# Weighing the values in a causal attention: four column tiles against three full-width matmuls in split precision

## The chip, the cores and the metric

The kernel runs on one NeuronCore of a Trainium2 chip, as one program. The metric is the device time of one execution in microseconds. Three runs of the kernel before took 1425.13, 1425.35 and 1425.63 us, median 1425.35. The engines are TensorE (PE in the rows, PEld for its weight loads), VectorE (DVE), ScalarE (ACT), GpSimd (POOL) and SyncE (SP), which issues DMAs.

## The reference

The input is 16 sequences of 128 tokens with 256 features, and a context of the same shape. Two layers follow, each an attention and a feed-forward part. The change lies in the attention of the second layer, with 32 heads of 8 dimensions in 8 groups; the four heads of a group share keys and values:

```python
q = (Q @ w_q.T).reshape(B, S, G, HG, HD)
k = (K @ w_k.T).reshape(B, S, G, HD)
v = (V @ w_v.T).reshape(B, S, G, HD)
scores = jnp.einsum('bnghd,bmgd->bnghm', q, k) / scale
scores = jnp.where(pad, NEG_INF, scores)
scores = jnp.where(causal, scores, NEG_INF)
attn = jax.nn.softmax(scores, axis=-1)
out = jnp.einsum('bnghm,bmgd->bnghd', attn, v).reshape(B, S, D)
return out @ w_o.T + b_o
```

The line with `attn, v` is what the change computes in another way. Behind this attention comes a feed-forward part with 8 experts, where each token goes to the one with the largest logit. So the values must keep nearly the precision of fp32 up to the logits.

## The kernel before

The kernel is five instruction streams, one for each engine, written out by hand. Each waits on semaphores that the others raise, and each runs strictly in the order in which it is written. Stages follow one another: attention of layer one (with FP8 rounding), its feed-forward part, attention of layer two, experts.

The attention of layer two works through 64 items, four for each of the 16 sequences. An item `i` is two groups of one sequence, so eight heads. Its work is spread over a loop in `n`, and every engine takes in step `n` a part of several items:

- TensorE computes the raw scores of item `n` (L1514 adds the mask, L1519 the products) into `PA`, and VectorE takes their maxima (L1746). The raw scores of the next item wait for them, as `PA` is the only buffer.
- TensorE computes the scores of item `n-8` again, turned, keys on the partitions, and shifted by the maxima (L1548). The maxima of a sequence have come by a turn on TensorE (L1533), a copy on ScalarE (L1680) and a DMA (L1466).
- ScalarE takes the exponential of item `n-8` (L1687) into `P1`, and GpSimd clears the part above the diagonal in place (L1868).
- TensorE weighs the values of item `n-11` (L1560).
- ScalarE copies the weighed values of two items out (L1695), TensorE turns them (L1578), and VectorE divides them by the sum of the weights (L1755, L1760).
- Once a sequence the result is turned (L1585), copied (L1701), projected (L1595) and added to the residual (L1765). For the next layer rows are normalised (L1779), turned (L1609) and their logits computed (L1617), L1779 in a few steps only.

`P1` holds 128 keys by 1024: the eight heads by 128 queries. In the weighing the stationary operand is a tile of 32 columns, of which nine are used: the 8 dimensions of the value and a one, which gives the sum of the weights. The zeros around them are written once (L1794), the values by GpSimd for each sequence (L1858). For each of four slots one matmul streams 256 columns, two heads, in fp32, and writes its own 32 partitions of `OT`:

```python
for x_ in range(4):
    t = pe.matmul(OT[u % 2][32 * x_:32 * x_ + 32, 256 * e:256 * e + 256], V1[b % 2][:, g0 + x_ // 2, :],
                  of_slots(P1[i % 4])[:, x_], start=True, stop=True)
```

A pair of items, `u`, fills one bank. A plain fp32 matmul stands in the trace as two records. In the steps from 11 to 63 all parts are at work; from 64 on there are no raw scores, and the last weighing is in step 74.

Of the kernel before, what the change touches and what calls it, by code (L numbers as in the profile page):

```python
# [22 lines left out]
G = 8  # L23
N = G * NB
# [41 lines left out]
def build(nc, x, xctxT, maskT, maskrow, small, wqT, wqxT, wkT, wvT, wkvT, smooth, wprojT, gateT, upT, downT, downs,  # L66
# [3 lines left out]
    with ctx:  # L70
# [1317 lines left out]
        WO = sb("WO", [128, 2, H])  # L1388
        V1 = [sb(f"V1{i}", [128, G, 32]) for i in range(2)]
        fill2 = sb("fill2", [128, 1024])  # L1390
        AO = [sb(f"AO{i}", [128, H]) for i in range(2)]
        AOT = sb("AOT", [128, 2, 128])
        rl = sb("rl", [128, 2, 8])
        WG = sb("WG", [128, 2, E])
        fill0 = sb("fill0", [128, 736])
        OTS = [sb(f"OTS{i}", [128, 512]) for i in range(2)]
        fill3 = sb("fill3", [128, 3072])
        P1 = [sb(f"P1{i}", [128, 1024]) for i in range(4)]
        fill1 = sb("fill1", [128, 768])
        Q6 = sb("Q6", [128, 4, 16, 512], BF16)  # L1400
# [16 lines left out]

        s_vpz, s_vp, s_xb = (sem(n) for n in ("vpz", "vp", "xb"))

# [29 lines left out]

        def of_slots(p1):  # L1450

            return p1[:].rearrange("p (h x n) -> p x h n", h=2, n=128)

# [97 lines left out]
        def pe_weigh_1(pe, i):  # L1551
            b, g0, tok_ = heads_at(i)
            u, e = divmod(i, 2)
            if i % 4 == 0:
                pe.wait_ge(s_vp, b + 1)
            if u >= 2 and e == 0:
                pe.wait_ge(s_rt, N + u - 1)
            pe.wait_ge(s_sel, i + 1)
            for x_ in range(4):
                t = pe.matmul(OT[u % 2][32 * x_:32 * x_ + 32, 256 * e:256 * e + 256], V1[b % 2][:, g0 + x_ // 2, :],  # L1560
                              of_slots(P1[i % 4])[:, x_], start=True, stop=True)
            t.then_inc(s_LO, 1)

        def pe_turn_1(pe, u):
            b = u // 2
            pe.wait_ge(s_rt, N + u + 1)
            if u % 2 == 0:
                pe.wait_ge(s_mte, min(b + 3, NB))
                if b:
                    pe.wait_ge(s_oe, b)  # L1570
            if u % 2 and b:
                pe.wait_ge(s_add, N + b)
            if u % 2 and b >= 5:
                pe.wait_ge(s_xt, min(b - 4, 8))
            for j in range(4):
                e, half = divmod(j, 2)
                o = 256 * half + 128 * e
                t = pe.transpose(TR[u % 2][:, o:o + 128], OTS[u % 2][:, 128 * j:128 * j + 128], identf[:])  # L1578
            t.then_inc(s_T2, 1)
# [102 lines left out]
        def act_expo_1(a, i):  # L1682
# [4 lines left out]
            a.activation(P1[i % 4][:], STB, ACT.Exp, bias=mcf[:, b:b + 1], scale=SC1).then_inc(s_ex, 1)  # L1687

        def act_evac_out(a, u):
            a.wait_ge(s_LO, N + 2 * u + 2)  # L1690
            if u == 0:
                a.wait_ge(s_ql, 8)
            if u >= 2:
                a.wait_ge(s_T2, N + u - 1)
            a.activation(OTS[u % 2][:], OT[u % 2][:], ACT.Copy).then_inc(s_rt, 1)  # L1695
# [12 lines left out]
        def act_attention_1(a):  # L1708
# [3 lines left out]
            for n in range(8, LAST):  # L1712
# [28 lines left out]
        def dve_maximum_1(v, i):  # L1741
            b, d = divmod(i, 4)
            v.wait_ge(s_S, N + i + 1)
            if d == 0 and b >= 2:
                v.wait_ge(s_mt, b - 1)
            v.tensor_reduce(mxb[b % 2][:].rearrange("p (h a) -> p h a", h=2)[:, :, 4 * d:4 * d + 4],  # L1746
                            PA[:].rearrange("p (h a m) -> p h a m", h=2, m=128), AX, ALU.max).then_inc(s_mx, 1)

        def dve_normalise(v, u):
            b, hb = divmod(u, 2)  # L1750
            t4 = TR[u % 2][:].rearrange("p (h y c) -> p h y c", h=2, c=32)
# [7 lines left out]
            o = AO[b % 2][:, 128 * hb:128 * hb + 128].rearrange("p (y h d) -> p h y d", y=8, h=2)  # L1759
            v.tensor_tensor(o, t4[:, :, :, 0:8], rl[:].unsqueeze(3).broadcast_to([128, 2, 8, 8]), ALU.mult).then_inc(s_y0, 1)  # L1760

# [90 lines left out]
        def pool_values(p, b):  # L1852
# [568 lines left out]
```

## Time and profile before

| | us |
|---|---|
| median of three runs | 1425.35 |
| the profiled execution | 1425.13 |
| its span | 1423.4 |
| TensorE busy | 1302.0 (91%) |
| VectorE busy | 1091.0 (77%) |
| ScalarE busy | 952.1 (67%) |
| GpSimd busy | 749.1 (53%) |
| weighing matmuls L1560, first and last start | 1109.9, 1291.6 |

Busy shares are over the whole span, of which the attention of layer two is the part from about 1060 to 1300. A busy TensorE is not one at its peak: records of matmuls that overlap are merged, and the granted clock (PEclk, 1.00 is full) differs by stretch. The times of rows count from the start of the span. In a row of the timeline, what stands in brackets is idle time before the row's start and what ended it.

### The profile page before, as it was taken

Reading aid. Unit: us, or ns where it says so; the run is one execution under the profiler, and the core shown is the slowest. Engines: PE = TensorE matmul, PEld = TensorE weight load, DVE = VectorE, ACT = ScalarE, POOL = GpSimd, SP = SyncE. Lnnn points to the kernel's source line nnn. Section 1 sums busy time; section 2 is a strip of 40 time slices with the busy share of each in tenths; the row PEclk is TensorE's granted clock in tenths of the full one; section 3 lists DMA queues with packets and bytes.
Section 4 is the critical chain, followed back from the end, with each engine's and each line's share of the span. In section 5 each row is a group of like instructions: output and inputs, shape, how many; then the busy total and the mean of one; then the engine's idle time right before and its main releaser. Section 6 shows DMA issues by size and latency. Waiting matters only on the chain.

```text
span 1423.4 us, 29539 instructions
## 1 busy us (share of the span) xinstructions
PE 1302.0 (91%) x11516; PEld 1111.9 (78%) x11516; DVE 1091.0 (77%) x2141; ACT 952.1 (67%) x2110; POOL 749.1 (53%) x698
## 2 busy tenths in 40 slices
PE   1587999999999999999999999889998788996998
PEld 1577999999999999999999999767775333444998
DVE  7999888889889889889888888965345555656464
ACT  5897777877877877877887777653222454564675
POOL 5668557556557556656656643330001444453675
PEclk9699999999999999999999999999999898997899
DMA  3201010000000000000100100033544341106562
GB/s 112 60 9 30 17 23 17 16 24 16 17 23 16 24 16 16 29 11 17 31 9 16 57 2 2 16 123 51 73 73 63 69 54 46 46 2 220 181 237 96
DMA packets 59978, 69.76 MB, mean 49 GB/s; under 512 B 6811, under 2 KB 52091, under 8 KB 59712
## 3 DMA queue, kind: packets, MB, share of 16 engines
q1 hardware_dynamic: 56720, 58.64, 16.9%
q0 software_dynamic: 2944, 9.19, 1.8%
q8 instruction: 92, 1.51, 0.5%
q14 instruction: 46, 0.38, 0.1%
q10 hardware_dynamic: 176, 0.04, 0.0%
HBM read 55.56 MB, written 12.34 MB: 48 GB/s over the span
## 4 chain that ended last, share of the span: by engine, by line
PE 66%; DVE 16%; POOL 6%; DMA 4%; issue 4%; ACT 2%; SPq 1%; POOLq 0%; ACTq 0%; DVEq 0%
PE PC L453 7%; PE SS L419 6%; PE PO L435 5%; PE PA L387 4%; PE B L399 4%; PE PA L364 3%; PE B L1079 3%; PE PA L366 3%; PE PO L1063 2%; POOL WR L816 2%; DVE QN L700 2%; PE SS L2056 2%; PE B L2056 2%; PE B L2073 2%; PE PC L2073 2%
## 5 line engine op out<-in xcount | busy, mean ns | idle before, releaser
L873 POOL TENSOR_TENSOR RB<-YS,M 128x512 bf16<-128x512 f32 x128 | 163.5, 1277 | 254.4 <-DVE YS L726 254.4
L548 ACT ACTIVATE QT<-B,sm 128x256 f32<-128x256 f32 x256 | 131.1, 565 | 166.8 <-PE B L399 166.8
L419 PE MATMUL SS<-QT,KT 128*128 128x256 f32 x512 | 154.7, 397 | 9.4 <-DVE mx L681 9.0
L364 PE MATMUL PA<-WH,XQ 128*128 128x256 f32 x512 | 141.1, 307 | 20.9 <-POOL XQ L804 14.9
L869 POOL TENSOR_TENSOR yy<-vv,half 128x12 f32<-128x12 f32 x64 | 146.9, 2296 | 5.3
L366 PE MATMUL PA<-WL,XQ 128*128 128x256 f32 x512 | 130.3, 287 | 0.0
L1687 ACT ACTIVATE P<-PO,mcf 128x1024 f32<-128x1024 f32 x64 | 71.3, 1114 | 86.3 <-PE PO L1548 86.2
L700 DVE TENSOR_TENSOR QN<-QN,yy 128x512 f32<-128x512 f32 x128 | 122.5, 957 | 2.0 <-POOL yy L869 2.0
L1868 POOL TENSOR_SCALAR_AFFINE_SELECT P<-P 128x1024 f32<-128x1024 f32 x64 | 70.1, 1096 | 100.2 <-ACT P L1687 100.2
L681 DVE TENSOR_REDUCE mx<-SS 128x4 bf16<-128x512 f32 x128 | 88.1, 688 | 44.3 <-PE SS L411 44.2
L693 DVE TENSOR_REDUCE vv<-SQ 128x6 f32<-128x768 f32 x128 | 120.6, 943 | 0.0
L364 PEld LDWEIGHTS PA<-WH,XQ 128*128 128x128 f32 x512 | 98.9, 193 | 22.0 <-issue 15.2
L387 PE MATMUL PA<-W,XB 128*128 128x128 bf16 x1536 | 110.2, 223 | 3.4 <-POOL XB L804 3.4
L399 PE MATMUL B<-identf,QN 128*128 128x128 f32 x768 | 105.8, 274 | 6.2 <-ACT LNT L496 6.2
L1746 DVE TENSOR_REDUCE mxb<-PA 128x8 bf16<-128x1024 f32 x64 | 78.2, 1223 | 42.0 <-PE PA L1519 42.0
L551 ACT ACTIVATE KT<-B,sm 128x128 f32<-128x128 f32 x256 | 103.7, 464 | 0.0
L435 PE MATMUL PO<-V,PPP 128*128 128x129 f32 x512 | 100.0, 277 | 3.5 <-DVE Y L714 3.5
L435 PE MATMUL PO<-VR,PPP 128*128 128x129 f32 x512 | 99.5, 276 | 0.0
L366 PEld LDWEIGHTS PA<-WL,XQ 128*128 128x128 f32 x512 | 99.5, 194 | 0.0
L453 PE MATMUL PC<-PH,RT 128*128 128x256 f32 x512 | 92.7, 304 | 2.8 <-ACT RT L569 2.3
L387 PEld LDWEIGHTS PA<-W,XB 128*128 128x128 bf16 x1536 | 88.1, 99 | 9.2 <-issue 3.7
L399 PEld LDWEIGHTS B<-identf,QN 128*128 128x128 f32 x768 | 88.9, 143 | 6.7 <-issue 6.7
(335 smaller groups left out, 4083.3 us busy)
## 6 DMA issues: line engine op xcount, KB each, us to landing
W<-in_w SPq DMA_DIRECT2D x16, 1024.0 KB
Q<-qsc SPq DMA_DIRECT2D x48, 128.0 KB
WR<-in_wprojT SPq DMA_DIRECT2D x16, 256.0 KB, 3.0
K<-ksc SPq DMA_DIRECT2D x12, 256.0 KB
qsc<-T POOLq DMA_DIRECT2D x8, 384.0 KB, 3.0
X<-in_x SPq DMA_DIRECT2D x4, 512.0 KB, 7.8
CR<-in_xctxT SPq DMA_DIRECT2D x8, 256.0 KB, 3.0
RSM<-rsm_d SPq DMA_DIRECT2D x16, 128.0 KB, 4.3
```

Of the source, the lines that this page charges most:

```text
L364: pe.matmul(PA[:, 256 * k:256 * k + 256], XQ[:, k, c, bs], wh[:, c, 256 * k:256 * k + 256], start=c == 0, stop=False)
L366: t = pe.matmul(PA[:, 256 * k:256 * k + 256], XQ[:, k, c, bs], wl[:, c, 256 * k:256 * k + 256], start=False, stop=c == 1)
L387: t = pe.matmul(PA[:, 768 + 128 * k:896 + 128 * k], XB[:, k, c, bs], wb[:, c, part, 128 * k:128 * k + 128], start=c == 0 and part == 0, st ...
L399: t = pe.transpose(dst, QN[i % 4][:, 128 * h:128 * h + 128], identf[:])
L419: pe.matmul(SS[:, 256 * z:256 * z + 256], k[:, 128 * z:128 * z + 128], q[:, 256 * z:256 * z + 256], start=True, stop=False)
L435: t = pe.matmul(PO[:, z, 129 * j:129 * j + 129], p[:, 128 * h:128 * h + 128], v[j][:, 1 - z, :], start=True, stop=True)
L453: t = pe.matmul(PC[:, 0:256], RT[:, 128 * h:128 * h + 128], w[:, h, :], start=n == 0 and h == 0, stop=n == 1 and h == 3)
L548: a.activation(QT[i % 2][:, o:o + 256], B1[:, o:o + 256], ACT.Identity, bias=col(n + "b"), scale=col(n + "w"))
L693: v.tensor_reduce(w_[:, 6 * h:6 * h + 6], SQ[:].rearrange("p (h d) -> p h d", d=128), AX, ALU.add).then_inc(s_red, 1)
L700: v.tensor_tensor(q[:, 0:4], q[:, 0:4], y[:, 6 * h:6 * h + 4].unsqueeze(2).broadcast_to([128, 4, 128]), ALU.mult).then_inc(s_mul, 1)
L869: p.tensor_tensor(yy[j % 2][:], v_, half[:], ALU.pow).then_inc(s_rstd, 1)
L873: p.tensor_tensor(RB[i % 2][:], YS[:], M[:], ALU.subtract).then_inc(s_rb, 1)
```

## The change

The two groups of an item are now treated apart, and each matmul uses all 128 columns of the array.

- The first group of an item (`parity(..., 0)`, 512 columns of `P1`) is split in two: a high part, rounded to fp32r by a copy on ScalarE (`act_upper`), and the rest, by a subtraction, half of it on VectorE (`dve_lower`) and half on GpSimd (`pool_lower`). The values of that group are split as well: high parts in nine columns and low parts in the nine beside them, in the same tile `VE`. Two fp32r matmuls stream the high and the low part through it.
- The second group stays in plain fp32: one matmul of 512 columns through `VO`.
- All six matmuls of a pair of items add up in one bank. Columns of `VE` and `VO` that belong to another slot are zero.
- After the turn VectorE adds the products of the low values to those of the high ones before it divides: normalising has four operations in place of two.
- GpSimd writes the values of a sequence with three operations in place of one. The tiles are cleared with four operations of 512 columns in place of two of 256.
- New tiles `PH1`, `PL1` (three each), `VE`, `VO` lie where `fill2`, `fill3` and parts of other fillers lay.

```diff
-            for x_ in range(4):
-                t = pe.matmul(OT[u % 2][32 * x_:32 * x_ + 32, 256 * e:256 * e + 256], V1[b % 2][:, g0 + x_ // 2, :],
-                              of_slots(P1[i % 4])[:, x_], start=True, stop=True)
-            t.then_inc(s_LO, 1)
+            pe.wait_ge(s_lo1, i + 1)
+            pe.wait_ge(s_lo2, i + 1)
+            e = g0 // 2
+            pe.matmul(OT[u % 2][:], VE[b % 2][:, e, :], PH1[i % 3][:], start=i % 2 == 0, stop=False)
+            pe.matmul(OT[u % 2][:], VE[b % 2][:, e, :], PL1[i % 3][:], start=False, stop=False)
+            pe.matmul(OT[u % 2][:], VO[b % 2][:, e, :], parity(P1[i % 4], 1), start=False, stop=i % 2 == 1).then_inc(s_LO, 1)
...
+        def act_upper(a, i):
+            a.wait_ge(s_sel, i + 1)
+            if i >= 3:
+                a.wait_ge(s_LO, N + i - 2)
+            a.activation(PH1[i % 3][:], parity(P1[i % 4], 0), ACT.Copy).then_inc(s_up1, 1)
...
+                if 0 <= n - 9 < N1:
+                    act_upper(a, n - 9)
...
+        def dve_lower(v, i):
+
+            v.wait_ge(s_up1, i + 1)
+            v.tensor_tensor(PL1[i % 3][:, 0, :], P1[i % 4][:, 0:256], PH1[i % 3][:, 0, :], ALU.subtract).then_inc(s_lo1, 1)
...
-            v.reciprocal(rl[:], t4[:, :, :, 8]).then_inc(*vs.up())
+            v.tensor_copy(low[:], t4[:, :, ::2, 9:17]).then_inc(*vs.up())
+            v.reciprocal(rl[:], t4[:, :, :, 8])
+            v.wait_ge(*vs.at())
+            v.tensor_tensor(t4[:, :, ::2, 0:8], t4[:, :, ::2, 0:8], low[:], ALU.add).then_inc(*vs.up())
...
+                if 0 <= n - 10 < N1:
+                    dve_lower(v, n - 10)
...
-            p.tensor_copy(V1[b % 2][:, :, 0:9], VS[:, b]).then_inc(s_vp, 1)
+            ve, vo = (VS[:, b].rearrange("p (a k z) c -> p a k z c", a=2, z=2)[:, :, :, z] for z in range(2))
+            hi, lo = (in_slots(VE[b % 2], o) for o in (0, 9))
+            p.tensor_copy(hi, ve).then_inc(s_vp, 1)
+            p.tensor_copy(in_slots(VO[b % 2], 32), vo).then_inc(s_vp, 1)
+            p.wait_ge(s_vp, 3 * b + 1)
+            p.tensor_tensor(lo, ve, hi, ALU.subtract).then_inc(s_vp, 1)
...
+        def pool_lower(p, i):
+            p.wait_ge(s_up1, i + 1)
+            p.tensor_tensor(PL1[i % 3][:, 1, :], P1[i % 4][:, 512:768], PH1[i % 3][:, 1, :], ALU.subtract).then_inc(s_lo2, 1)
...
+                if 0 <= n - 9 < N1:
+                    pool_lower(p, n - 9)
```

The order on TensorE, from the output projection of one sequence (L1595, after it L1603) through the next step, before:

```order
L1595 MATMUL PC<-WO,AOT 128x256 x2
L1578 MATMUL SS<-identf,OTS 128x128 x4
L1514 MATMUL PA<-MS,identb 128x512 x2
L1519 MATMUL PA<-K,Q 128x128 x8
L1548 MATMUL PO<-Q,K 128x256 x4
L1560 MATMUL B<-P,V 32x256 x4
```

and in the changed kernel (`PE` and `PL` are the high and low part of `P1`):

```order
L1603 MATMUL PC<-WO,AOT 128x256 x2
L1586 MATMUL SS<-identf,OTS 128x128 x4
L1521 MATMUL PA<-MS,identb 128x512 x2
L1526 MATMUL PA<-K,Q 128x128 x8
L1555 MATMUL PO<-Q,K 128x256 x4
L1568 MATMUL B<-PE,VE 128x512
L1569 MATMUL B<-PL,VE 128x512
L1570 MATMUL B<-P,VO 128x512
```

Only the last entry has changed: four matmuls became three, of four times the width and twice the length.

The order on VectorE, from the maxima of one step to those of the step with the residual, before:

```order
L1746 TENSOR_REDUCE mxb<-PA 128x2x4 x2
L1755 RECIPROCAL rl<-SS 128x16
L1760 TENSOR_TENSOR AO<-SS,rl 128x2x8x8
L1765 SCALAR_TENSOR_TENSOR X<-PC,th,X 128x256
L1746 TENSOR_REDUCE mxb<-PA 128x2x4 x2
```

and in the changed kernel:

```order
L1762 TENSOR_REDUCE mxb<-PA 128x2x4
L1768 TENSOR_TENSOR PL<-P,PE 128x256
L1776 COPY low<-SS 128x64
L1777 RECIPROCAL rl<-SS 128x16
L1779 TENSOR_TENSOR SS<-SS,low 128x8x8
L1784 TENSOR_TENSOR AO<-SS,rl 128x4x4x8
L1789 SCALAR_TENSOR_TENSOR X<-PC,th,X 128x256
L1762 TENSOR_REDUCE mxb<-PA 128x2x4
```

Three operations are new between one reduction of the maxima and the next, the subtraction ahead of all of them.

## Rows read from the trace of the kernel before

**Rows 1.** Stretches: window, length, engines' busy time, PEclk, DMA share, GB/s

```profile
1100.00:1130.00 30.00, 25.46 (x220) 10.31 (x218) 15.68 (x20) 16.22 (x23) 15.12 (x18) 0.84 0.30 57
...
1190.00:1220.00 30.00, 26.01 (x222) 12.30 (x222) 14.96 (x28) 12.44 (x18) 10.84 (x19) 0.81 0.04 12
...
1250.00:1270.00 20.00, 19.01 (x205) 9.35 (x202) 12.09 (x18) 12.44 (x18) 9.72 (x12) 1.00 0.01 2
1270.00:1292.00 22.00, 20.14 (x205) 10.44 (x203) 10.24 (x32) 15.44 (x24) 14.43 (x17) 1.00 0.18 58
```

**Rows 2.** Waits of PE from 1109 to 1270: total us, times, longest

```profile
PE PA L1514 <- DVE mxb L1746: 10.5, 15, 3.4
PE SS L1585 <- ACT MT L1680: 5.9, 10, 0.9
PE PC L1595 <- DMA WG<-in_wgate: 2.5, 1, 2.5
PE PO L1548 <- DMA Q<-MT: 2.1, 2, 1.3
```

**Rows 3.** Timeline of a cycle: start, length, engine, line, operation

```profile
1256.51 0.59 PE L1514 MATMUL PA<-MS,identb 128*128 128x512 bf16 x2
...
1257.68 0.64 PE L1560 MATMUL B<-P,V 128*32 128x256 f32 x8
...
1258.25 1.13 PE L1595 MATMUL PC<-WO,AOT 128*128 128x256 f32 x4
...
1259.66 0.59 PE L1514 MATMUL PA<-MS,identb 128*128 128x512 bf16 x2
1259.86 0.26 DVE L1755 RECIPROCAL rl<-SS 128x16 f32<-128x16 f32 x1 [1.16 <-PE SS L1578]
...
1260.36 0.48 DVE L1765 SCALAR_TENSOR_TENSOR X<-PC,th,X 128x256 f32<-128x256 f32 x1
...
1260.75 1.22 DVE L1746 TENSOR_REDUCE mxb<-PA 128x8 bf16<-128x1024 f32 x1
...
1262.02 0.60 PE L1514 MATMUL PA<-MS,identb 128*128 128x512 bf16 x2 [0.18 <-DVE mxb L1746]
...
1263.78 0.66 PE L1578 MATMUL PC<-identf,OTS 128*128 128x128 f32 x4
...
1264.28 0.60 PE L1514 MATMUL PA<-MS,identb 128*128 128x512 bf16 x2
...
1265.58 1.11 ACT L1687 ACTIVATE P<-PO,mcf 128x1024 f32<-128x1024 f32 x1 [1.15 <-PE PO L1548]
...
1266.06 0.61 PE L1617 MATMUL PC<-WG,ZX 128*128 128x8 f32 x4
...
1266.99 0.41 PE L1585 MATMUL SS<-identf,AO 128*128 128x128 f32 x2 [0.32 <-ACT MT L1680]
...
1267.23 0.38 PE L1514 MATMUL PA<-MS,identb 128*128 128x512 bf16 x1
```

**Rows 4.** The weighing matmuls L1560: count, ns min/median/max, first and last start

```profile
L1560 PE MATMUL B<-P,V x512: 378/403/637, 1109.9 to 1291.6; 128*32 128x256 f32 x171
```

**Rows 5.** Timeline, feed-forward stage: fp32r matmuls of 512 columns in a row

```profile
957.38 0.40 PE L1063 MATMUL SS<-XH,GL 128*128 128x512 f32 x1
...
957.61 0.40 PE L1063 MATMUL SS<-XL,GH 128*128 128x512 f32 x1
```

**Rows 6.** Chain of work: two fp32 512-column matmuls; weighing at half clock

```profile
1107.17 1.72 PE PC L1142 x4
...
1174.49 1.01 PE B L1560 x8
```

**Rows 7.** Single lines: count, ns min/median/max, first, last start

```profile
L514 ACT ACTIVATE CH<-CR x8: 613/631/776, 6.3 to 125.4; 128x512 fp32r<-128x512 f32 x8
...
L1863 POOL TENSOR_TENSOR X<-X,BO x16: 717/728/892, 1101.7 to 1283.5; 128x256 f32<-128x256 f32 x16
...
L1760 DVE TENSOR_TENSOR AO<-SS,rl x16: 291/292/292, 1121.7 to 1297.2; 128x128 f32<-128x128 f32 x16
```

More of the change, by code:

```diff
@@ L1388, in build @@
         WO = sb("WO", [128, 2, H])
-        V1 = [sb(f"V1{i}", [128, G, 32]) for i in range(2)]
-        fill2 = sb("fill2", [128, 1024])
+        VE = [sb(f"VE{i}", [128, 4, 128], FR) for i in range(2)]
+        VO0 = sb("VO0", [128, 4, 128])
         AO = [sb(f"AO{i}", [128, H]) for i in range(2)]
         AOT = sb("AOT", [128, 2, 128])
-        rl = sb("rl", [128, 2, 8])
+        rl = sb("rl", [128, 4, 4])
+        low = sb("low", [128, 4, 2, 8])
         WG = sb("WG", [128, 2, E])
-        fill0 = sb("fill0", [128, 736])
+        fill0 = sb("fill0", [128, 672])
         OTS = [sb(f"OTS{i}", [128, 512]) for i in range(2)]
-        fill3 = sb("fill3", [128, 3072])
+        PH1 = [sb(f"PE1{i}", [128, 2, 256], FR) for i in range(3)]
+        PL1 = [sb(f"PL1{i}", [128, 2, 256], FR) for i in range(3)]
         P1 = [sb(f"P1{i}", [128, 1024]) for i in range(4)]
-        fill1 = sb("fill1", [128, 768])
+        VO = [VO0, sb("VO1", [128, 4, 128])]
+        fill1 = sb("fill1", [128, 256])
         Q6 = sb("Q6", [128, 4, 16, 512], BF16)
@@ L1415, in build @@
         s_sel, s_ot1, s_oe = (sem(n) for n in ("sel", "ot1", "oe"))
-        s_vpz, s_vp, s_xb = (sem(n) for n in ("vpz", "vp", "xb"))
+        s_vpz, s_vp, s_up1, s_lo1, s_lo2, s_xb = (sem(n) for n in ("vpz", "vp", "up1", "lo1", "lo2", "xb"))
         s_mt, s_mte = sem("mt"), sem("mte")
@@ L1448, in of_block, with parity, in_slots @@
             return b // 4, slice(128 * (b % 4), 128 * (b % 4) + 128)
-        def of_slots(p1):
-            return p1[:].rearrange("p (h x n) -> p x h n", h=2, n=128)
+        def parity(p1, odd):
+            return p1[:].rearrange("p (h n) -> p h n", h=2)[:, :, 256 * odd:256 * odd + 256]
+        def in_slots(tile, o):
+            return tile[:].rearrange("p (a k) (u c) -> p a (k u) c", a=2, u=2)[:, :, ::3, o:o + 9]
         def sp_next_rows(sp, k):
@@ L1552, in pe_weigh_1 @@
             b, g0, tok_ = heads_at(i)
-            u, e = divmod(i, 2)
+            u = i // 2
             if i % 4 == 0:
-                pe.wait_ge(s_vp, b + 1)
-            if u >= 2 and e == 0:
+                pe.wait_ge(s_vp, 3 * b + 3)
+            if u >= 2 and i % 2 == 0:
                 pe.wait_ge(s_rt, N + u - 1)
-            pe.wait_ge(s_sel, i + 1)
-            for x_ in range(4):
-                t = pe.matmul(OT[u % 2][32 * x_:32 * x_ + 32, 256 * e:256 * e + 256], V1[b % 2][:, g0 + x_ // 2, :],
-                              of_slots(P1[i % 4])[:, x_], start=True, stop=True)
-            t.then_inc(s_LO, 1)
+            pe.wait_ge(s_lo1, i + 1)
[4 more added lines that the diff above has]
+            pe.matmul(OT[u % 2][:], VO[b % 2][:, e, :], parity(P1[i % 4], 1), start=False, stop=i % 2 == 1).then_inc(s_LO, 1)
         def pe_turn_1(pe, u):
@@ L1575, in pe_turn_1 @@
             for j in range(4):
-                e, half = divmod(j, 2)
-                o = 256 * half + 128 * e
-                t = pe.transpose(TR[u % 2][:, o:o + 128], OTS[u % 2][:, 128 * j:128 * j + 128], identf[:])
+                pp, half = divmod(j, 2)
+                o = 256 * half + 128 * pp
+                t = pe.transpose(TR[u % 2][:, 128 * j:128 * j + 128], OTS[u % 2][:, o:o + 128], identf[:])
             t.then_inc(s_T2, 1)
@@ L1747, in dve_maximum_1 @@
                             PA[:].rearrange("p (h a m) -> p h a m", h=2, m=128), AX, ALU.max).then_inc(s_mx, 1)
+        def dve_lower(v, i):
+            v.wait_ge(s_up1, i + 1)
+            v.tensor_tensor(PL1[i % 3][:, 0, :], P1[i % 4][:, 0:256], PH1[i % 3][:, 0, :], ALU.subtract).then_inc(s_lo1, 1)
         def dve_normalise(v, u):
             b, hb = divmod(u, 2)
-            t4 = TR[u % 2][:].rearrange("p (h y c) -> p h y c", h=2, c=32)
+            t4 = TR[u % 2][:].rearrange("p (j g c) -> p j g c", g=4, c=32)
             v.wait_ge(s_T2, N + u + 1)
@@ L1758, in dve_normalise @@
                 v.wait_ge(s_ot1, b - 1)
-            o = AO[b % 2][:, 128 * hb:128 * hb + 128].rearrange("p (y h d) -> p h y d", y=8, h=2)
-            v.tensor_tensor(o, t4[:, :, :, 0:8], rl[:].unsqueeze(3).broadcast_to([128, 2, 8, 8]), ALU.mult).then_inc(s_y0, 1)
+            o = AO[b % 2][:, 128 * hb:128 * hb + 128].rearrange("p (g j d) -> p j g d", j=4, d=8)
+            v.tensor_tensor(o, t4[:, :, :, 0:8], rl[:].unsqueeze(3).broadcast_to([128, 4, 4, 8]), ALU.mult).then_inc(s_y0, 1)
         def dve_residual_1(v, b):
@@ L1792, in dve_clear_values @@
             v.wait_ge(s_qst[2], 32)
-            for v1 in V1:
-                t = v.memset(v1[:], 0.0)
+            for vp in VE + VO:
+                t = v.tensor_scalar(vp[:].rearrange("p g n -> p (g n)"), identf[:, 0:1].broadcast_to([128, 512]), 0.0, None,
+                                    ALU.mult)
             t.then_inc(s_vpz, 1)
```

## The prediction

> **What bounds the kernel now.** I read the share of busy time by stretch first. The change touches only the second attention stage; its weighing matmuls run from 1109.9 to 1291.6 us [rows 4]. From 1250 to 1270 TensorE is busy 19.01 of 20 us at granted clock 1.00, VectorE 12.09, ScalarE 12.44 and GpSimd 9.72 [rows 1]. The reader is to see that one engine is near full there and the other three are at half to three fifths. Earlier it is less even: 25.46 of 30 us at clock 0.84, and 26.01 of 30 at 0.81 [rows 1].
>
> Second, the waits of TensorE, which say what takes the rest. Over 161 us it waits 10.5 us for the maxima reduction of VectorE, 5.9 for the copy of the turned maxima by ScalarE, 2.5 for the load of the gate weights and 2.1 for the maxima that travel through a DMA [rows 2].
>
> Third, the timeline of one regular cycle. Steps repeat in fours, each starting with the mask matmul L1514, and the starts give their lengths [rows 3]:
> - A, the step with the output projection: 1256.51 to 1259.66, 3.15 us. TensorE works all of it.
> - B, the step with the residual: 1259.66 to 1262.02, 2.36 us. It ends on VectorE: reciprocal at 1259.86, residual at 1260.36, maxima from 1260.75 for 1.22 us, and L1514 then shows 0.18 us of idle time for them.
> - C, the plain step: 1262.02 to 1264.28, 2.26 us. TensorE goes from the turns L1578 (1263.78) straight on; the maxima reduction ends at about the same time.
> - D, the step with the turned maxima: 1264.28 to 1267.23, 2.95 us. L1585 stands idle 0.32 us for the copy L1680, which follows the exponential of 1265.58.
>
> A cycle is 10.72 us. So TensorE sets A and C, VectorE sets B, and ScalarE sets D.
>
> **The change, part by part.**
>
> *The weighing.* Before, a step issues four matmuls of 32 weight columns and 256 moving columns. They stand in the trace as eight halves with a median of 403 ns each, 512 in 64 steps [rows 4]. Eight times 403 ns is 3.2 us, and the eight of a step together show 0.64 [rows 3]: they run side by side. What a step pays is from L1560 at 1257.68 to L1595 at 1258.25: 0.57 us [rows 3].
>
> After, a step issues three matmuls over all 128 columns, one behind the other, 512 moving columns each. Two are fp32r. Such matmuls start 957.61 - 957.38 = 0.23 us apart [rows 5]. One is plain fp32: four records, two matmuls, take 1.72 us, so 0.86 each [rows 6]. The sum is 0.23 + 0.23 + 0.86 = 1.32 us, and with 0.05 for the change over from the shifted scores, of which the old group shows about as much, 1.37. TensorE gains 1.37 - 0.57 = 0.80 us a step. Bounds: 0.75 with nothing for the change over, 0.90 with 0.15.
>
> The rows show a group of four sharing the array. The Trainium skill, "TensorE: Matmul & The Clock Gate", Part 3 on packing small matmuls, states the same for outputs put in distinct column groups and gives 2.38 times for three of them; that speaks against this change. Estimated by that page's pace, the old group would cost four times half of 0.86, over 2.38, or 0.72 us, the gain of TensorE would be 0.65 a step, and the total about 7 us less than mine. The trace has 0.57, so I keep that.
>
> *What the cycle becomes.* In A and C TensorE has nothing to cover it: +0.80 each, to 3.95 and 3.06.
>
> In B TensorE starts weighing 1.17 us into the step, as in A, so it would be done at 1.17 + 1.37 = 2.54, and at 2.8 where a turn of the next layer's rows follows. VectorE needs more. Normalising gets two more operations (a copy and an addition of 64 elements out of PSUM). The nearest rows are the reciprocal of 16 elements at 0.26 [rows 3] and the product of 128 at 0.29 [rows 7]; I take 0.25 each and 0.50 for the pair, bounds 0.3 to 0.7. The new subtraction of 256 elements, nearest row the residual of 256 at 0.48 [rows 3], stands ahead of the normalising. It waits for ScalarE's new copy, which follows the exponential of the step before; that copy of 512 elements takes about what L514 does, 0.63 [rows 7]. In A it would be done at 1.3 + 1.1 + 0.6 = 3.0 and the subtraction at 3.5, before A ends at 3.95: hidden. So B is 0.20 to the turns, 0.55 + 0.50 to normalise, 0.48 for the residual, 1.22 for the maxima, 0.06 to TensorE: 3.01, or +0.65.
>
> In D the order is the same, but D has 0.95 us of cover ahead of L1585, from the end of the weighing to the copy of the maxima. In the cycles without logits (6 of 13) the new group fits almost whole: +0.03. In the other 7, L1617 at 1266.06 takes up to 0.61 of the cover [rows 3], and +0.40 is left. Mean +0.23. VectorE there: subtraction done at 0.5 (its copy ends at the end of C), normalising at 1.6, maxima at 2.85, under the 2.98 to 3.35 of TensorE.
>
> A cycle so gains 0.80 + 0.65 + 0.80 + 0.23 = 2.48 us. Between the first weighing and the last raw scores lie 53 steps, 13.25 cycles: 32.9 us.
>
> *What is taken back there.* The waits for the gate weights and for the travelling maxima, 2.5 + 2.1 us [rows 2], go: the transfers start at the same steps, and three steps later are now 1 to 2 us further on. -4.6. Of the 10.5 us of waits for VectorE, some 8 lie in five long steps (two roots, two scalings, the routing constants, the longest 3.4 us [rows 2]). There VectorE is the end before and after, and the 0.65 to 0.80 of the step is mostly covered. -3.5.
>
> *The clock.* 30 us at 0.84 and 30 at 0.81 [rows 1] are 9.6 and 11.4 us at the lower of the two levels, 1.2 GHz. They follow the idle stretches, the waits above. With four of them gone I take off 2 us. Bounds: 10 if all of it stays at 2.4 GHz, and nothing gained but something lost if the low stretches stay: the old group takes 1.01 us there [rows 6], the new would take twice 1.32, 2.64, so +1.6 instead of +0.8 in some eight steps, +6.
>
> *The tail.* From 1270 there are no raw scores. Eleven weighings remain, 11 x 0.80 = 8.8, and TensorE has 22 - 20.14 = 1.9 us free [rows 1]: +6.9. The last two normalisings stand on the chain that leads to the experts, two operations longer each: +1.0.
>
> *Other edits.* GpSimd gets a subtraction of 256 elements a step, by L1863 0.73 us [rows 7], and two small operations in every fourth step; with its select it is at about 9 of 13 us a cycle, and its result is due a full step later. ScalarE gets 0.63 a step: 12.44 of 20 becomes some 15 of 24. Both at nothing; if either were late by a step, the maxima of VectorE, queued behind its subtraction, would be late and TensorE's next raw scores with them. Clearing four value tiles in place of two falls into the query projection of step 10, 1.72 us and more of TensorE work [rows 6]. The buffers fill places that were held free, so the expert stage keeps its layout.
>
> *The shape of the array.* Each old group is entered and left with a change from another tile shape; its 0.57 holds about 0.1 us above the streaming of two halves. The Trainium skill, "TensorEngine Tiling (Array Packing)", Key Properties, states that changing the tiling mode drains TensorE. By that rule the change saves at most that 0.1 us a step, 5 us in all, since the shifted scores use part of the rows and the drain ahead of the group stays.
>
> *Sum.* 32.9 - 4.6 - 3.5 - 2.0 + 6.9 + 1.0 = 30.7 us. The profiled execution took 1425.13 us (span 1423.4 and 1.7 around it), within 0.3 of the median, 1425.35. Forecast: 1456 us.
>
> **Rivals.**
>
> *1. The denser TensorE work ends the low clock.* For it: from 1250 on, where TensorE hardly stands idle, the clock is 1.00 [rows 1], and the new cycle has as little idle time from its start. Against: two roots, two scalings and the constants still make idle stretches. Gains 8 more than I took and perhaps 3 by cover: 1445 us.
>
> *2. The longer chain between engines ends the steps.* Exponential, select, copy, subtraction and then, in order on VectorE, maxima: if the copy takes 0.8 or the subtraction 0.8, C and D grow by some 0.3 each behind VectorE and the low clock stays. For it: VectorE waits in order, and its load goes from 12.1 in 20 to about 16.5 in 24. Against: there is 0.4 us of room in A. 13 x 0.6 + 6: 1470 us.
>
> *3. Not slower: the new weighing hides.* One mechanism: the end of each step is the chain raw scores, maxima, next raw scores, about 2.3 us, and TensorE's work under it is free. For it: B and D do end elsewhere. Against: A and C have no idle time. It decides only if the new group costs under 0.57 + 0.2 us, that is if the fp32 matmul of 512 columns took 0.3 where the trace has 0.86. With the waits of 4.6 us and the clock it would give 1418 to 1425.
>
> *4. The change does not do what it says*, for instance that the three matmuls overlap as the four did. All three write the same partitions of one bank, and the rows of 512 columns show none of it [rows 5, 6]. It falls together with rival 3.
>
> **How the numbers follow.** Forecast 0.58, rival 1 0.19, rival 2 0.18, rivals 3 and 4 0.03, the remaining 0.02 to something worse than all. The unknown costs (0.75 to 0.90 a step, 0.3 to 0.7 for normalising, -8 to +6 for the clock) give the range 1440 to 1471. A measurement tells 0.2%, 2.9 us, from no change. Slower 0.96, the same 0.02, faster 0.02.
>
> **What would show it.** In the profile after: the three weighing matmuls about 1.35 us from the first to the next operation; a regular cycle of 13.2 us with steps near 3.95, 3.0, 3.05 and 3.0 to 3.35; TensorE above 90% busy from 1140 on; no wait for the gate weights; the tail from the last raw scores 5 to 9 us longer; the expert stage unchanged in length. Wrong would make it: weighing below 1.1 or above 1.6 us, B or D above 3.6 with TensorE waiting for VectorE, or the clock at 0.8 through the whole stage.

## The result: 1.8% slower, TensorE nearly full

The changed kernel takes 1454.12 us (median of four runs, 1452.17 to 1455.78) against 1425.49 for the kernel before: ratio 1.0184, interval 1.0167 to 1.0203. The forecast was 1456, the range 1440 to 1471. Five more executions on record took 1449.16 to 1452.75; over all nine the median is 1452.68, 27.2 us above the kernel before.

The profiled execution of the changed kernel has a span of 1457.6 us, 3.6 more than the longest of these nine (1447.4 to 1454.0). So its pieces are compared one by one, and its length is not taken for the median.

Stretches of the changed kernel; columns: window, length, busy time of TensorE, its weight loads, VectorE, ScalarE and GpSimd, granted clock, DMA share, GB/s:

```profile
1160.00:1190.00 30.00, 30.00 (x213) 16.15 (x210) 24.66 (x51) 18.80 (x30) 22.84 (x33) 1.00 0.31 40
1190.00:1220.00 30.00, 25.39 (x179) 13.66 (x177) 23.31 (x46) 15.29 (x25) 19.61 (x31) 0.99 0.17 54
...
1250.00:1270.00 20.00, 19.32 (x137) 10.89 (x137) 16.96 (x32) 10.95 (x18) 12.66 (x16) 1.00 0.25 82
1270.00:1295.00 25.00, 25.00 (x175) 14.24 (x175) 18.84 (x34) 16.06 (x26) 18.06 (x24) 1.00 0.01 2
```

In the stretch from 1250 to 1270 of the kernel before TensorE was busy 19.01 of 20 us [rows 1]. Now its records cover every microsecond from 1160 to 1190 and from 1270 to 1295 (their ends are modelled, so a short wait can lie hidden there); the long step of the routing constants lies in the stretch with 25.39. VectorE went from 12.09 of 20 to 16.96 of 20, and is not full.

What TensorE still waits for, from 1109 to 1295; columns: total us, times, longest:

```profile
PE PA L1521 <- DVE mxb L1762: 6.9, 5, 3.6
PE PC L1603 <- DMA WG<-in_wgate: 2.1, 1, 2.1
```

The waits for the copy of the maxima (5.9 us) and for the travelling maxima (2.1 us) of [rows 2] are gone. The wait for the gate weights is not: 2.1 us where it was 2.5. This one wait differs between executions of kernels that are alike up to there: side work alone has 4.1 us of it, the changed kernel with the order of its three matmuls turned has none.

One cycle of the changed kernel, steps B, C, D and A; columns: start, length, engine, line, operation:

```profile
1281.31 0.59 PE L1521 MATMUL PA<-MS,identb 128*128 128x512 bf16 x2
1281.51 0.23 DVE L1776 COPY low<-SS 128x64 f32<-128x64 f32 x1 [0.26 <-PE SS L1586]
...
1282.26 0.48 DVE L1789 SCALAR_TENSOR_TENSOR X<-PC,th,X 128x256 f32<-128x256 f32 x1
...
1282.48 0.50 PE L1568 MATMUL B<-PE,VE 128*128 128x512 f32 x1
...
1282.65 1.21 DVE L1762 TENSOR_REDUCE mxb<-PA 128x8 bf16<-128x1024 f32 x1
1282.82 0.39 PE L1569 MATMUL B<-PL,VE 128*128 128x512 f32 x1
...
1283.05 1.02 PE L1570 MATMUL B<-P,VO 128*128 128x512 f32 x2
...
1283.78 1.09 POOL L1900 TENSOR_SCALAR_AFFINE_SELECT P<-P 128x1024 f32<-128x1024 f32 x1 [1.95 <-ACT P L1695]
...
1283.90 0.38 PE L1617 MATMUL PC<-identf,ZX 128*128 128x128 f32 x2
...
1284.12 0.59 PE L1521 MATMUL PA<-MS,identb 128*128 128x512 bf16 x2
...
1284.26 0.89 DVE L1768 TENSOR_TENSOR PL<-P,PE 128x256 fp32r<-128x256 f32 x1 [0.39 <-ACT PE L1701]
...
1284.84 0.89 POOL L1905 TENSOR_TENSOR PL<-P,PE 128x256 fp32r<-128x256 f32 x1
...
1286.73 0.60 PE L1586 MATMUL PC<-identf,OTS 128*128 128x128 f32 x4
...
1287.16 0.59 PE L1521 MATMUL PA<-MS,identb 128*128 128x512 bf16 x2
...
1289.92 0.51 PE L1625 MATMUL PC<-WG,ZX 128*128 128x8 f32 x4
...
1290.29 0.41 PE L1593 MATMUL SS<-identf,AO 128*128 128x128 f32 x2
...
1290.54 0.59 PE L1521 MATMUL PA<-MS,identb 128*128 128x512 bf16 x2
...
1293.15 1.02 PE L1603 MATMUL PC<-WO,AOT 128*128 128x256 f32 x4
...
1294.01 0.60 PE L1586 MATMUL SS<-identf,OTS 128*128 128x128 f32 x4
...
1294.45 0.59 PE L1521 MATMUL PA<-MS,identb 128*128 128x512 bf16 x2
```

The starts of the mask matmul L1521 give the lengths: B 2.81, C 3.04, D 3.38, A 3.91 us. That is 13.14 against 10.72 in [rows 3]. In the earlier cycles, before there are turns and logits for the next layer, B is 2.62 and D 2.98, and the cycle is 12.55. No L1521 and no L1593 in this cycle has idle time ahead of it, and TensorE ends all four steps. In the earlier cycles it does not: there B ends on VectorE's maxima, as the kernel without the low product shows below. The weighing takes from 1282.48 to 1283.90, 1.42 us, against 0.57.

Where the time went, from anchors on TensorE in the two profiled executions:

| piece | before | after | more |
|---|---|---|---|
| start to the first raw scores | 1061.8 | 1063.1 | 1.3 |
| to the first weighing | 48.2 | 49.9 | 1.7 |
| to the last raw scores (step 11 to step 63) | 160.5 | 181.6 | 21.1 |
| to the last weighing | 21.2 | 28.4 | 7.2 |
| to the first turn of the experts' tokens | 25.8 | 28.2 | 2.4 |
| to the end | 106.0 | 106.6 | 0.6 |

The pieces are rounded; they add up to 34.3, where the medians differ by 28.6. Pieces that the change does not touch hold 1.3 and 0.6 us of that.

### The profile page after: what moved, and what is told of

Read it like the earlier page. It is cut to its first block, busy times and chain, and to the rows that moved or that the text cites. A ratio compares the mean times of both kernels' runs of the same rounds, so it can differ in the third digit from the quotient of the medians.

```text
span 1457.6 us, 29426 instructions
## 1 busy us (share of the span) xinstructions
PE 1349.2 (93%) x11260; PEld 1149.4 (79%) x11260; DVE 1150.8 (79%) x2271; ACT 985.6 (68%) x2174; POOL 809.1 (56%) x794
## 4 chain that ended last, share of the span: by engine, by line
PE 70%; DVE 15%; POOL 6%; issue 3%; DMA 3%; SPq 2%; ACT 1%; POOLq 0%; DVEq 0%; ACTq 0%
PE PC L453 7%; PE SS L419 6%; PE PO L435 5%; PE PA L387 4%; PE B L399 4%; PE PA L364 3%; PE B L1079 3%; PE PA L366 3%; PE B L1570 3%; PE PO L1063 2%; DVE QN L700 2%; POOL WR L816 2%; PE SS L2094 2%; PE PA L1521 2%; PE B L2094 2%
## 5 line engine op out<-in xcount | busy, mean ns | idle before, releaser
L419 PE MATMUL SS<-QT,KT 128*128 128x256 f32 x512 | 156.0, 399 | 10.5 <-DVE mx L681 10.2
L364 PE MATMUL PA<-WH,XQ 128*128 128x256 f32 x512 | 141.6, 308 | 19.6 <-POOL XQ L804 14.8
L726 DVE SCALAR_TENSOR_TENSOR YS<-Y,M 128x512 f32<-128x512 bf16 x128 | 88.7, 693 | 4.4
```

The costliest lines, as they stand in the source:

```text
L364: pe.matmul(PA[:, 256 * k:256 * k + 256], XQ[:, k, c, bs], wh[:, c, 256 * k:256 * k + 256], start=c == 0, stop=False)
L419: pe.matmul(SS[:, 256 * z:256 * z + 256], k[:, 128 * z:128 * z + 128], q[:, 256 * z:256 * z + 256], start=True, stop=False)
```

## The experiments

Each kernel was run beside the kernel before, whose medians were 1426.33 us for the first four, 1428.67 for the next four and 1427.24 for the last two. The differences below are to these. In each of the three sets the executions of the kernel before lie 7 to 11 us apart (1422.39 to 1433.43 in the first), so a few us between two kernels of four executions each decide nothing.

| kernel | us | to the kernel before | ratio, interval |
|---|---|---|---|
| side work alone | 1445.94 | +19.6 | 1.0126, 1.0089 to 1.0163 |
| matmuls alone | 1454.69 | +28.4 | 1.0187, 1.0150 to 1.0223 |
| old weighing twice | 1435.24 | +8.9 | 1.0060, 1.0040 to 1.0081 |
| plain fp32, full width | 1467.44 | +41.1 | 1.0290, 1.0251 to 1.0329 |
| subtraction on VectorE only | 1454.83 | +26.2 | 1.0193, 1.0170 to 1.0216 |
| low product left out | 1449.70 | +21.0 | 1.0149, 1.0117 to 1.0181 |
| constants spread, changed kernel | 1445.37 | +16.7 | 1.0117, 1.0095 to 1.0140 |
| constants spread, kernel before | 1423.61 | -5.1 | 0.9961, 0.9940 to 0.9981 |
| constants and scalings spread, kernel before | 1420.42 | -6.8 | 0.9946, 0.9926 to 0.9966 |
| order of the three matmuls | 1451.61 | one run | |

### Side work alone, and matmuls alone

The first takes the kernel before and adds the copy and the subtractions:

```diff
             b, g0, tok_ = heads_at(i)
             u, e = divmod(i, 2)
...
+            pe.wait_ge(s_lo1, i + 1)
+            pe.wait_ge(s_lo2, i + 1)
             pe.wait_ge(s_sel, i + 1)
             for x_ in range(4):
...
+                if 0 <= n - 9 < N1:
+                    act_upper(a, n - 9)
...
+                if 0 <= n - 10 < N1:
+                    dve_lower(v, n - 10)
...
+                if 0 <= n - 9 < N1:
+                    pool_lower(p, n - 9)
```

> The kernel before with the added work of ScalarE, VectorE and GpSimd (copy to the high part, both subtractions) and its waits, but with the old weighing in four column tiles; the high and low parts are computed and not used. Theory T (TensorE's longer weighing ends the steps of the changed kernel, the side work hides under it): the old cycle of 10.7 us is too short to hide all of it, since the subtraction stands ahead of the maxima; B and D should grow by 0.5 to 0.8 us each, 1438 to 1445 us. Rival R (the chain copy, subtraction, maxima is what the changed kernel pays): 1450 us or more, as much as the whole change.

The second takes the changed kernel and stops the side work after three items:

```diff
-            pe.wait_ge(s_lo1, i + 1)
-            pe.wait_ge(s_lo2, i + 1)
+            pe.wait_ge(s_sel, i + 1)
+            pe.wait_ge(s_lo1, min(i + 1, 3))
+            pe.wait_ge(s_lo2, min(i + 1, 3))
...
-                if 0 <= n - 9 < N1:
+                if 0 <= n - 9 < 3:
                     act_upper(a, n - 9)
```

> The changed kernel, with the copy and both subtractions left out after the third item (the matmuls read the old high and low parts, so the values weighed are not those of the item). Theory T: TensorE pays the whole, 1451 to 1455 us. Rival R: without the side chain the time falls to 1445 us or less.

This kernel keeps the longer normalising on VectorE and the three operations for the values on GpSimd; only copy and subtraction are gone.

The matmuls alone cost 28.4 us, the whole of the change (28.6), and the later cycles are the same to 0.01 us: A 3.90, B 2.82, C 3.04, D 3.38. TensorE's waits there, with the same columns as above:

```profile
PE PA L1521 <- DVE mxb L1763: 4.1, 3, 2.6
PE PC L1604 <- DMA WG<-in_wgate: 3.7, 1, 3.7
```

The side work alone costs 19.6 us, just above what theory T gave (1438 to 1445; measured 1445.94). Its waits of TensorE for the maxima, from 1109 to 1275, and a step C of its timeline:

```profile
PE PA L1519 <- DVE mxb L1761: 15.6, 19, 4.1
```

```profile
1254.56 0.60 PE L1519 MATMUL PA<-MS,identb 128*128 128x512 bf16 x2
...
1255.48 0.89 DVE L1767 TENSOR_TENSOR PL<-P,PE 128x256 fp32r<-128x256 f32 x1 [0.97 <-ACT PE L1700]
...
1256.29 1.21 DVE L1761 TENSOR_REDUCE mxb<-PA 128x8 bf16<-128x1024 f32 x1
...
1257.56 0.61 PE L1519 MATMUL PA<-MS,identb 128*128 128x512 bf16 x2 [0.58 <-DVE mxb L1761]
```

The reader is to see the chain of rival R at work, in the short cycle. Raw scores start at 1254.56. The subtraction could not start before 1255.48, when ScalarE's copy was there, and took 0.89 us; the maxima behind it ran from 1256.29; TensorE could go on at 1257.56, 3.0 us after it began, where C was 2.26. This step is a long one, behind a step A of 5.80. In the regular cycles A stays at 3.15 and B is 2.77; C and D are mostly 2.79 and 2.95, or 2.27 and 3.26. Theory T had named B and D with 0.5 to 0.8 each. TensorE waits 15.6 us for VectorE, against 10.5 in [rows 2], and it spends more time at the lower clock level (below).

28.4 and 19.6 do not add up to 28.6. Either part alone lengthens the step, and under the longer matmuls the side work adds nothing that these runs resolve. Rival R was right about the chain and wrong about the changed kernel.

### The weighing by itself: twice, and in plain fp32

```diff
-            for x_ in range(4):
+            for x_ in (*range(4), *range(4)):
                 t = pe.matmul(OT[u % 2][32 * x_:32 * x_ + 32, 256 * e:256 * e + 256], V1[b % 2][:, g0 + x_ // 2, :],
```

> The kernel before with every group of four column tiles issued twice (same result). Theory T: a group adds 0.45 to 0.57 us to TensorE in steps A and C and in the tail, and B and D cover it: 1.0 to 1.2 us a cycle, 13 to 16 us plus 5 in the tail, 1443 to 1447 us. Rival (weighing is not on the path): 1426 us. Rival (the tiles do not run side by side, four cost 1.7 us): 1480 us or more.

A step C of it:

```profile
1265.16 0.60 PE L1514 MATMUL PA<-MS,identb 128*128 128x512 bf16 x2
...
1266.34 1.07 PE L1560 MATMUL B<-P,V 128*32 128x256 f32 x16
1267.34 0.66 PE L1578 MATMUL PC<-identf,OTS 128*128 128x128 f32 x4
1267.83 0.59 PE L1514 MATMUL PA<-MS,identb 128*128 128x512 bf16 x2
```

Sixteen records take 1266.34 to 1267.34, 1.00 us, against 0.57 for eight. So four more tiles cost 0.43, half of the 0.86 of a plain matmul of 512 columns, and so the estimate for one matmul of 256 columns. The four do run side by side, and the first group has 0.14 besides. The rival with 1.7 us has fallen, and so has the one in which weighing is not on the path: the interval leaves out 1426. A is 0.43 longer, C 0.41, B 0.08 at most, and D not at all, 0.92 a cycle. But the total is +8.9 and not +17 to +21. Of 13.25 cycles x 0.92 = 12.2 us only 5.4 arrive between the first weighing and the last raw scores of the profiled execution (165.9 us against 160.5). The expectation had left out what is taken back.

The changed kernel without the split, both groups in plain fp32:

```diff
-            pe.matmul(OT[u % 2][:], VE[b % 2][:, e, :], PH1[i % 3][:], start=i % 2 == 0, stop=False)
-            pe.matmul(OT[u % 2][:], VE[b % 2][:, e, :], PL1[i % 3][:], start=False, stop=False)
+            pe.matmul(OT[u % 2][:], VE[b % 2][:, e, :], parity(P1[i % 4], 0), start=i % 2 == 0, stop=False)
             pe.matmul(OT[u % 2][:], VO[b % 2][:, e, :], parity(P1[i % 4], 1), start=False, stop=i % 2 == 1).then_inc(s_LO, 1)
```

> The changed kernel without the split: both groups in plain fp32, two matmuls of 128 columns by 512, no copy and no subtraction. Theory T: TensorE's group takes 1.72 us and 0.1 for the change over instead of 1.43, so 0.39 more in nearly every step, 20 to 24 us above the changed kernel, 1474 to 1478 us. Rival R (side chain): the time falls below 1450 us, since the chain is gone.

A step A of it:

```profile
1266.39 1.12 PE L1567 MATMUL B<-P,VE 128*128 128x512 f32 x2
1267.35 1.02 PE L1568 MATMUL B<-P,VO 128*128 128x512 f32 x2
1268.21 1.03 PE L1601 MATMUL PC<-WO,AOT 128*128 128x256 f32 x4
1269.07 0.60 PE L1584 MATMUL SS<-identf,OTS 128*128 128x128 f32 x4
```

The first plain matmul takes 0.96 us to the next, the second 0.86: the first behind the shifted scores pays 0.10, and the group is 1.82. Every step is 0.38 to 0.40 longer than in the changed kernel. The total is 12.5 us above the changed kernel, each taken against its own kernel before, and not 20 to 24. In the profiled executions less time at the lower clock (below) stands against the longer steps; rival R, which had it fall below 1450, has fallen. The split to fp32r does gain something, against full width in plain fp32. Both lose to the column tiles.

### The low product left out

The middle one of the three matmuls is left out; the low part is computed and waited for. The values come out less precise.

> The changed kernel without the second of its three matmuls, the product with the low part of the weights; the low part is still computed and waited for. Theory T: 0.23 us off TensorE in every step, of which A and C give all, B and D up to 0.2 where a turn or the logits follow: 0.5 us a cycle early, 0.9 late, 9 us, plus 2.5 in the tail; but as shorter steps bring waits and low clock back, half of the 9 may be lost: 1443 to 1449 us. Rival (VectorE or ScalarE would end the steps next): 1452 or more.

The group falls from 1.43 to 1.19, and A, B, C and D of the later cycles to 3.67, 2.62, 2.82 and 3.15, 0.20 to 0.24 less each; of the earlier cycles only A and C are shorter. The total fell by 4.4 against the changed kernel's own measurement and by 5.2 against the kernel below that subtracts on VectorE only and was measured beside this one (+26.2), of some 10 that the steps alone make (9.1, and 1.1 in the tail). 1449.70 is just above the range, and its four executions lie between 1446.2 and 1454.0: more was taken back than the half I had allowed, but how much more is not shown.

An early step B of this kernel, which begins at 1176.25:

```profile
1177.60 1.22 DVE L1761 TENSOR_REDUCE mxb<-PA 128x8 bf16<-128x1024 f32 x1
1177.77 1.02 PE L1569 MATMUL B<-P,VO 128*128 128x512 f32 x2
...
1178.87 0.61 PE L1521 MATMUL PA<-MS,identb 128*128 128x512 bf16 x2
```

The plain matmul needs 0.86 us, so TensorE could have gone on at 1178.63. The maxima end at 1178.82 and the mask matmul follows at 1178.87. The step is 2.62 us long, as in the changed kernel, though TensorE has 0.23 less to do. So in the early cycles of the changed kernel too B ends on VectorE, with TensorE done at nearly the same moment. The early D stays at 2.97 and does not end on the weighing either.

### Both halves of the subtraction on VectorE

```diff
-            v.tensor_tensor(PL1[i % 3][:, 0, :], P1[i % 4][:, 0:256], PH1[i % 3][:, 0, :], ALU.subtract).then_inc(s_lo1, 1)
+            v.tensor_tensor(PL1[i % 3][:], parity(P1[i % 4], 0), PH1[i % 3][:], ALU.subtract).then_inc(s_lo1, 1)
...
-                if 0 <= n - 9 < N1:
-                    pool_lower(p, n - 9)
```

> The changed kernel with both halves of the subtraction on VectorE in one instruction of 512 columns, none on GpSimd. Theory T (TensorE ends every step, the two engines slow each other when both subtract, 0.89 us each where one alone takes 0.42 and 0.73): the one instruction takes 0.8 us or less, no more than the half does now, and the time stays within 3 us of the changed kernel, 1451 to 1457. Rival (no such slowing, the long rows are a matter of form): the instruction takes 1.6 us, B and D end on VectorE, 1463 us or more.

The subtractions, first in the changed kernel (half on each engine), then in the kernel that does three of them, then here; columns: count, duration ns min/median/max, first and last start, shape:

```profile
L1905 POOL TENSOR_TENSOR PL<-P,PE x64: 717/892/977, 1106.8 to 1319.0; 128x256 fp32r<-128x256 f32 x64
L1768 DVE TENSOR_TENSOR PL<-P,PE x64: 409/890/2017, 1107.9 to 1318.8; 128x256 fp32r<-128x256 f32 x64
```

```profile
L1906 POOL TENSOR_TENSOR PL<-P,PE x3: 723/887/887, 1104.9 to 1112.0; 128x256 fp32r<-128x256 f32 x3
L1769 DVE TENSOR_TENSOR PL<-P,PE x3: 417/419/1304, 1106.0 to 1113.9; 128x256 fp32r<-128x256 f32 x3
```

```profile
L1767 DVE TENSOR_TENSOR PL<-P,PE x64: 676/1149/1426, 1104.8 to 1314.0; 128x512 fp32r<-128x512 f32 x64
```

Twice the columns on VectorE take 1149 ns at the median and 676 at best. The time is the same as the changed kernel's, so no cost of the side work shows in either form. But the theory's figure of 0.8 us missed. GpSimd has no subtraction here, so two subtractions that slow each other are not what makes the long ones.

What lengthens them is the instruction that GpSimd has begun before, the select above all. In the cycle of the changed kernel the select runs from 1283.78 to 1284.87, and the subtraction that began at 1284.26 ends at 1285.15, 0.28 us behind it. In the changed kernel 60 of VectorE's 64 subtractions begin while GpSimd is at work, 50 of them beside the select and 7 beside its own half. Of the 60, 54 end 0.27 to 0.28 us behind that instruction, however early they began. The other four of the 64 take 0.41 to 0.42. With 512 columns most end 0.54 us behind the select, and the nine that begin with GpSimd idle take 0.68 to 0.69. So VectorE's subtraction makes next to no headway until GpSimd's instruction is done. The select keeps its 1.09 us.

### The long step

Step 40 makes five constants, VectorE and GpSimd in turn. In the kernel before it is 5.85 us long, and the two behind it 4.23 and 5.81 where 2.95 and 3.15 are regular; the clock there, from 1204 to 1216, is 0.57. The constants were made one at a time in steps 24, 28, 36, 40 and 44:

```diff
-                if n == 40:
-                    dve_routing_constants(v)
+                if n in CONST:
+                    dve_routing_constants(v, CONST.index(n))
...
-                if n == 40:
-                    pool_routing_constants(p)
+                if n + 2 in CONST:
+                    pool_routing_constants(p, CONST.index(n + 2))
```

> The kernel before with the five routing constants, now made in one go in step 40 by VectorE and GpSimd in turn (a step of 5.85 us), made one at a time in steps 24, 28, 36, 40 and 44. Theory S (that step costs its own 3.4 us of waiting and the low clock of the two steps behind it, 3 to 4 us more): 4 to 7 us less, 1419 to 1422. Rival (the lower clock comes anyway): 2 to 3 us less.

> The same spreading of the routing constants in the changed kernel. Theory S: 3.6 us of waiting and some low clock behind it go, 4 to 6 us less than the changed kernel, 1448 to 1450. Rival: 1452 or more.

TensorE alone from the first weighing to the last raw scores; columns: window, length, busy time, granted clock, DMA share, GB/s. The kernel before, the changed kernel, plain fp32, side work alone, spread in the kernel before, spread in the changed kernel:

```profile
1109.90:1270.40 160.50, 137.20 (x1360) 0.91 0.25 48
```

```profile
1113.00:1294.60 181.60, 172.58 (x1150) 0.96 0.22 42
```

```profile
1109.40:1299.40 190.00, 187.23 (x1151) 0.99 0.22 40
```

```profile
1113.10:1289.60 176.50, 146.93 (x1358) 0.85 0.24 44
```

```profile
1108.70:1262.80 154.10, 138.23 (x1358) 0.90 0.27 50
```

```profile
1110.20:1284.40 174.20, 168.09 (x1152) 0.99 0.24 44
```

With L the length and c the clock, 2 x (1 - c) x L is the time at 1.2 GHz: 29 us in the kernel before, 15 in the changed one, 4 with plain fp32, 53 with side work alone, 31 and 3 in the two with the constants spread. This is a term that moves: the kernels in which TensorE hardly stands idle have little of it, the one in which it stops most for another engine has most. But each figure is from one execution, and a clock rounded to 0.01 leaves some 2 us open either way. Over the first 1050 us, where all these kernels are the same, the traces of this study have between 13 and 34 us at 1.2 GHz. So 53 against 29 and 3 or 4 against 29 are differences, 31 against 29 or 15 against 3 need not be.

The kernel before gained 5.1 us, as theory S had it (4 to 7), though its 1423.61 is above the 1419 to 1422 named, as the kernel before was slower there too. The interval is 2.7 to 8.6 us and so touches the rival's 2 to 3. Steps 40 to 42 fell to 2.26, 2.95 and 3.15, their regular lengths. But the low clock came back elsewhere: step 34, where VectorE has one of its scalings, took 5.46 us at clock 0.51 and step 50, with the other, 5.77 at 0.50, where both had been 3.15. The time at the lower level is 31 us against 29. So the rival's low clock that comes anyway is seen in this trace, and theory S's saving of it is not. The changed kernel, spread, is 9 us below its first measurement, more than theory S gave; in the profiled executions steps 40 and 41 alone fell from 6.78 and 4.90 to 3.04 and 3.37. TensorE's waits there:

```profile
PE PA L1522 <- DVE mxb L1763: 3.4, 6, 0.8
PE PC L1604 <- DMA WG<-in_wgate: 2.9, 1, 2.9
```

The longest wait for the maxima is 0.8 us, where it was 3.6.

The scalings of the next layer's rows, four blocks in one go in steps 34 and 50, were then spread too:

> The kernel before with the routing constants spread as in the earlier run and, besides, the two scalings of four blocks (2.5 us of VectorE each, in steps 34 and 50) done one block a step. Theory S (each long step costs its wait and low clock behind it): another 1 to 4 us less than the spreading of the constants alone, 1418 to 1422 us at a median of 1426 for the kernel before. Rival (the lower clock comes anyway, and 0.7 us a step now stands ahead of the maxima in eight steps): no change or up to 2 us more.

It gave -6.8 us, ratio 0.9946. The two intervals overlap, so that it gains over the constants alone is not shown. Both are faster than the kernel before and than the changed one.

### The order of the three matmuls

The plain one was issued first. One run, with a profile.

> The changed kernel with the plain fp32 matmul issued first of the three. Theory (the first matmul behind the shifted scores, which use 49 rows of the array, pays 0.1 us for the change over, whichever it is): the plain one takes 0.95 us to the next, the two fp32r ones 0.23 each, the group 1.43, the time the same, 1451 to 1457. Rival (the 0.34 us belong to the fp32r matmul): plain 0.86, then 0.34 and 0.23.

The group stays at 1.42 us and the steps at 3.90, 2.82, 3.05, 3.38. But the single starts are 0.57, 0.63 and 0.22 us apart, which is neither expectation: the records of a plain matmul and of an fp32r one behind it overlap. The plain kernel above shows a plain matmul that pays 0.10 in first place; this one only shows that the sum does not depend on the order.

## Why the prediction held, step by step

*What ends the steps.* Forecast: TensorE in A and C and in the later D, VectorE in B. Shown: as forecast in A, C and D; in B VectorE in the early cycles, by a hair, and TensorE in the later ones. The kernel with the longer matmuls and no side work costs the whole.

*The weighing.* Forecast 1.37 against 0.57, +0.80. Measured 1.42, of which the first matmul 0.34 in place of 0.23. But what follows got shorter: the projection takes 0.86 to the turns (1293.15 to 1294.01) and took 0.97, the turns of C 0.43 against 0.50 [rows 3]. A grew by 0.76 and C by 0.78. The two sizes missed in opposite directions, and that the sum held is luck. So the old group had a cost behind it that the forecast had looked for inside its 0.57. The Trainium skill, "TensorEngine Tiling (Array Packing)", Key Properties, has changes of the tiling mode drain TensorE. The traces fit that, with some 0.1 us behind the narrow tiles and 0.10 ahead of the wide ones; no run here separates a drain from other costs of a first matmul.

*Step B* is the step that failed. Forecast 3.01, from VectorE. Measured 2.62 in the early cycles, from VectorE, and 2.82 from TensorE in the later ones, which have a turn. Two things were mis-sized. The added normalising was put at 0.50: in the rows of the cycle it starts at 1281.51 and the residual follows at 1282.26, 0.75 us, where the same took 0.50 in [rows 3] (1259.86 to 1260.36), so it costs 0.25. The added copy and addition overlap their neighbours in the trace. And the old operations were added up by their lengths, 0.55 and 0.48, where the rows show them overlapping: the residual starts 0.50 behind the reciprocal, and the maxima 0.39 behind the residual. Put with starts, VectorE's chain is 0.20 + 0.75 + 0.39 + 1.22 + 0.06 = 2.62.

*The subtraction.* Forecast 0.48, measured 0.89 at the median, as most of them are held up by GpSimd's select. It was on no path: in A it is hidden as forecast, and in the others the longer step covers it. The forecast came out right there by its cover and not by its price.

*Step D.* Forecast 2.98 without and 3.35 with logits, measured 2.98 and 3.38.

*The cycles.* Forecast 32.9 us. Measured 6.25 x (12.55 - 10.72) + 7 x (13.14 - 10.72) = 28.4. Of the 4.5 that are missing, 3.8 are step B (0.39 in 6.25 cycles, 0.20 in 7) and the rest is mostly A and C.

*What is taken back.* Forecast 4.6 + 3.5 + 2.0 = 10.1. Measured 28.4 - 21.1 = 7.3. The wait for the gate weights did not go (2.1 us left of 2.5); as the variants have between 0 and 4.1 us of it, the forecast had no ground to book it. The low clock went by more than forecast, 14 us of it less; how many us of the total that was, no run separates.

*The tail.* Forecast +6.9 to the last weighing, measured +7.2. The chain behind it was to grow by 1.0, for two normalisings; they grew by 0.25 to 0.3 each. The piece to the experts grew by 2.4 in that profile; in the profiles of the other kernels it is between 0.2 and 3.9 longer than in the kernel before, also where normalising is the old one, so this is not a cost of the change that I can name.

*Edits at nothing.* The piece before the first weighing was 1.7 us longer in the changed kernel and with side work alone, 0.4 with matmuls alone, which clears the same four tiles. So the clearing was hidden. Nor is it the copy and the subtraction: the changed kernel with its constants spread is the same up to there and has 0.4, and with the subtraction on VectorE only it is nothing (48.2 us). The surplus differs between executions, and its cause stays open.

Two errors of 4.5 and 2.8 us went in opposite directions, and the total missed by 2. The mechanism, TensorE's longer weighing under which the side work hides, is shown; that the total came so close is in part luck.

## What to carry to other kernels

Price a matmul by what it keeps others from doing: four narrow tiles side by side in slow fp32 (0.57 us) beat three full-width matmuls of which two are nearly four times as fast each (1.42 us), since half of the heads stay in one plain fp32 matmul, which alone takes 0.86 us, and nothing runs beside it. Take the lengths of a chain from start to start, not from the operations' own lengths, which overlap. Before pricing work on other engines, ask which steps they end: the same side work cost 19.6 us alone and nothing that shows under the longer matmuls. And in a pipeline with irregular waits do not multiply the length of the regular cycle by their number: 7 of 28 us were taken back in the changed kernel and 7 of 12 with the old weighing twice, beside waits and low clock that went.

## What the runs showed of the hardware

- VectorE's subtraction of 256 columns out of the SBUF takes 0.41 to 0.42 us with GpSimd idle. Where a GpSimd instruction on the SBUF already runs (the select of 1.09 us, its own half of the subtraction), it ends some 0.28 us behind that one, at the median 0.89 us long. With 512 columns it is 0.68, and 0.54 behind the select.
- A group of four column tiles, 256 columns each in plain fp32, takes 0.57 us, a second one right behind it 0.43. The work behind such tiles took 0.07 to 0.11 us more than behind a full-width matmul.
- TensorE's time at 1.2 GHz in the same stage was between 3 and 53 us in kernels that differ in how often TensorE stops, one execution each. The same code, the first 1050 us, had 13 to 34. Spreading one long step took the low clock from the steps behind it, and in that trace it stood in two other steps.
